# Queries kept past their stage, projection one part a slot, second product tile by tile from weights held on chip

### What is the reference?

```python
x = x + tanh(g_xattn[0]) * wkv(time_decay, time_first, layernorm(x), ctx)
x = x + tanh(g_ffn[0])   * bitlinear(gelu(bitlinear(layernorm(x), w1)), w2)
x = x + tanh(g_xattn[1]) * attention(layernorm(x), ctx, Wq, bq, Wkv, bkv, Wp, bp)
x = x + tanh(g_ffn[1])   * gated(layernorm(x), w1, w2, w3)

def attention(x, cond, ...):          # 16 heads of 32, 2048 queries, 2048 keys
    q = fq_sym((x @ Wq + bq) / sqrt(32), axis=-1)      # 8-bit rounding per row
    k = fq_sym(keys, axis=-1); v = fq_sym(values, axis=2)
    attn = fq_unsigned(softmax(q @ k.T))               # 8-bit rounding per row
    return (attn @ v) @ Wp + bp

def gated(x, w1, w2, w3):             # hidden size 1408, ternary weights
    return ((sigmoid(x @ t(w1).T) * (x @ t(w2).T)) @ t(w3).T)
```

### What was edited?

- The query tile (`g.queries`) and a buffer for all second-product weights (`g.down_home`, 1.4 MB) are allocated ahead of the second stage and live through the last one. The ring from which the second stage stores its queries lies in that buffer. The first tile's queries are loaded inside the second stage. `q_scratch` has the shape (tile, piece, 128, 512), so each of a tile's three stores writes one whole block; before it was (tile, group of heads, 96, 512) and each store wrote a third of four blocks. A load of queries now reads 32 rows of each of three blocks.
- The second stage no longer waits at its end for the query stores and the stores of x; the waits stand in the last stage before what needs them. The second-product weights come in one load at slot 16.
- `bp` is cut on POOL at the end of the second stage into three bfloat16 pieces, on partitions 0, 32 and 64; the bias product is bfloat16 instead of float32.
- The projection does one part in each of four slots, in the second half of the slot; before it did one in each half of two slots. Statistics, normalisation and turning of rows move by up to one slot. The scaling of `wp` by POOL moves from ahead of the first unit to slots 12 to 15.
- The second product runs all 11 steps for the second row tile of a pair, then all 11 for the first, over 9 slots that begin two slots earlier; each tile is finished and stored when its own product is done. Its loads, 88 of 128 KB, are gone, and the places for streamed weights hold first-product weights alone.

```diff
         wstep = t.sb("wstep", [P, 2, 3])
         moments, power = t.sb("moments", [P, NT, 2]), t.sb("power", [P, 1])
         wq, bias = t.sb("wq", [P, DC, D]), t.sb("bias", [P, D])
+        bp_rows, bp_piece, bp_cut = t.sb("bp_rows", [P, D]), t.sb("bp_piece", [P, D], BF16), t.sem("bp_cut")
         XC, XCT = t.sb("XC", [P, 2, D]), t.sb("XCT", [P, 2, DC, P])
-        QF, QP, QT = t.sb("QF", [P, D]), t.sb("QP", [P, 2, D], BF16), t.sb("QT", [P, GRP, DC, P], BF16)
+        QF, QP, QT = t.sb("QF", [P, D]), t.sb("QP", [P, 2, D], BF16), g.query_ring
...
         raw_in, tern_out = [t.sem(f"raw_in{k}") for k in range(RAWS)], [t.sem(f"tern_out{k}") for k in range(TERNS)]
-        v_in, q_out = [t.sem(f"v_in{k}") for k in range(VR)], [t.sem(f"q_out{k}") for k in range(GRP)]
+        v_in, g.q_out = [t.sem(f"v_in{k}") for k in range(VR)], [t.sem(f"q_out{k}") for k in range(GRP)]
+        g.queries_blank = t.sem("queries_blank")
+        g.queries_in = [t.sem(f"queries_in{k}") for k in range(4)]
         g.first_keys_in, g.keys_in = t.sem("first_keys_in"), [t.sem(f"keys_in{k}") for k in range(4)]
...
             sp.dma_start(bias[:], bq.rearrange("(a n) -> a n", a=1).broadcast_to([P, D])).then_inc(bq_in, 16)
-            sp.wait_ge(bp_blank, 1)
-            sp.dma_start(g.bp[0:1, :], bp.rearrange("(a n) -> a n", a=1)).then_inc(bp_in, 16)
+            sp.dma_start(bp_rows[:], bp.rearrange("(a n) -> a n", a=1).broadcast_to([P, D])).then_inc(bp_in, 16)
...
-                        sp.dma_start(q_scratch[m, :, piece * HD:(piece + 1) * HD, :],
-                                     QT[:, r].rearrange("p c r -> p (c r)")).then_inc(q_out[r], 16)
+                        sp.dma_start(q_scratch[m, piece], QT[:, r].rearrange("p c r -> p (c r)")).then_inc(g.q_out[r], 16)
                 m = n - VALUE + VR
                 if VR <= m < NT:
                     load_value(m)
+                if n == NT:
+                    sp.wait_ge(g.q_out[0], 48)
+                    for k in range(4):
+                        sp.dma_start(g.queries[0:3 * HD, 4 * k:4 * k + 4, :],
+                                     q_scratch[0, :, k * HD:(k + 1) * HD, :].rearrange("v d (h r) -> v d h r", h=4)
+                                     ).then_inc(g.queries_in[k], 16)
                 if n == NT + 1:
                     sp.wait_ge(h_summed, 4 * NT)
                     for h in range(HEADS // 4):
...
                 if KEPT <= m < NT:
                     sp.wait_ge(x_done, m + 1)
-                    sp.dma_start(x_scratch[:, m - KEPT, :], g.X[:, m, :]).then_inc(x_out, 16)
+                    sp.dma_start(x_scratch[:, m - KEPT, :], g.X[:, m, :]).then_inc(g.x_out, 16)
             sp.wait_ge(bp_in, 16)
-            for r in range(GRP):
-                sp.wait_ge(q_out[r], NT // GRP * 48)
             for i in range(TERNS):
                 sp.wait_ge(tern_out[i], SLICES // TERNS * 16)
-            sp.wait_ge(x_out, (NT - KEPT) * 16)
 
...
             pool.memset(power[:], -0.5).then_inc(powered, 1)
-            pool.memset(g.bp[:], 0.0).then_inc(bp_blank, 1)
+            pool.memset(g.bp[:].bitcast(U32), 0).then_inc(bp_blank, 1)
+            pool.wait_ge(bp_blank, 1)
+            pool.memset(g.queries[3 * HD:4 * HD].rearrange("p h r -> p (h r)").bitcast(U32), 0).then_inc(g.queries_blank, 1)
...
+            pool.wait_ge(centered, NT)
+            pool.wait_ge(bp_blank, 1)
+            pool.wait_ge(bp_in, 16)
+            for k in range(2):
+                nc.gpsimd.tensor_copy(bp_piece[:], bp_rows[:]).then_inc(bp_cut, 1)
+                pool.wait_ge(bp_cut, 3 * k + 1)
+                nc.gpsimd.tensor_copy(g.bp[32 * k:32 * k + 1, :], bp_rows[32 * k:32 * k + 1, :]).then_inc(bp_cut, 1)
+                pool.wait_ge(bp_cut, 3 * k + 2)
+                nc.gpsimd.tensor_tensor(bp_rows[:], bp_rows[:], bp_piece[:], ALU.subtract).then_inc(bp_cut, 1)
+                pool.wait_ge(bp_cut, 3 * k + 3)
+            nc.gpsimd.tensor_copy(g.bp[64:65, :], bp_rows[64:65, :]).then_inc(bp_cut, 1)
+            pool.wait_ge(bp_cut, 7)
...
 TURN_AT = NORM_AT + 3
+SCALE_AT = HEADS - DC
 PROJECT_AT = TURN_AT + 1
-GAIN_AT = PROJECT_AT + 3
-STATS_AT = GAIN_AT + 4
-NORMALIZE_AT = (WINDOW + 15, WINDOW + 19 - 16)
-X_TURN_AT = (WINDOW + 17, WINDOW + 21 - 16)
+GAIN_AT = PROJECT_AT + DC + 1
+STATS_AT = GAIN_AT + 2
+NORMALIZE_AT = (WINDOW + 14, WINDOW + 19 - 16)
+X_TURN_AT = (WINDOW + 16, WINDOW + 21 - 16)
 UP_AT = WINDOW + 24
-DOWN_AT = UP_AT + 2 * HC1 + 3
-PAIR = 8
-STEPS = 2 * PAIR - 2
+DOWN_AT = UP_AT + 2 * HC1 + 1
+DRAWS = 9
+FINISH_AT = (DOWN_AT + DRAWS, DOWN_AT + DRAWS // 2 + 1)
 XSCALE = 32.0
 HSCALE = 2 * XSCALE
-SLOTS = DOWN_AT + PAIR + (NT // GROUP - 1) * WINDOW + 2
-SPAN = 3 * HC1 + 1
-PLACES = 8
+SLOTS = DOWN_AT + DRAWS + (NT // GROUP - 1) * WINDOW + 3
+PLACES = 4
...
         wp = t.sb("wp", [P, DC, D])
-        QT = t.sb("QT", [P, HEADS, P], BF16)
...
         half_gate, power = t.sb("half_gate", [P, 1]), t.sb("power", [P, 1])
         X = g.X
+        DW = g.down_home
...
-            if not 0 <= grp < NT // GROUP or r >= PAIR - 1:
+            if not 0 <= grp < NT // GROUP or r >= DRAWS:
                 return []
-            step, count = 2 * r + half, 2 * HC1
-            return [(grp, i // 2, i % 2) for i in range(step * count // STEPS, (step + 1) * count // STEPS)]
...
+            return [(grp, 1 - n // HC1, n % HC1) for n in range(step * count // (2 * DRAWS), (step + 1) * count // (2 * DRAWS))]
+
+        def place(n, first=0, width=2 * D):
+
+            lo = n % PLACES * 2 * D + first
             return places[:, lo:lo + width]
...
             def load_queries(q, k):
 
-                if q:
-                    sp.wait_ge(scored, 2 * ((q - 1) * HEADS + 4 * k + 3) + 2)
+                sp.wait_ge(g.q_out[q % GRP], (q // GRP + 1) * 48)
+                sp.wait_ge(scored, 2 * ((q - 1) * HEADS + 4 * k + 3) + 2)
                 sp.dma_start(QT[0:3 * HD, 4 * k:4 * k + 4, :],
-                             q_scratch[q, k].rearrange("p (h r) -> p h r", h=4)).then_inc(qt_in[k], 16)
+                             q_scratch[q, :, k * HD:(k + 1) * HD, :].rearrange("v d (h r) -> v d h r", h=4)
+                             ).then_inc(qt_in[k], 16)
 
             def load_up(grp, j):
 
-                position = up_position(grp, j)
-                if position >= PLACES:
-                    sp.wait_ge(*used(position - PLACES + 1))
-                sp.dma_start(place(position, 0, 2 * D), up_scratch[j]).then_inc(w_in[position % PLACES], 16)
-
-            def load_down(grp, j):
-
-                position = down_position(grp, j)
-                sp.wait_ge(*used(position - PLACES))
-                sp.dma_start(place(position), down_scratch[:, j * D:(j + 1) * D]).then_inc(w_in[position % PLACES], 16)
-
-            for k in range(4):
-                load_queries(0, k)
+                n = grp * HC1 + j
+                if n >= PLACES:
+                    sp.wait_ge(upped, n - PLACES + 1)
+                else:
+                    sp.wait_ge(g.x_out, (NT - KEPT) * 16)
+                sp.dma_start(place(n), up_scratch[j]).then_inc(w_in[n % PLACES], 16)
...
+                if s == HEADS:
+                    for r in range(GRP):
+                        sp.wait_ge(g.q_out[r], NT // GRP * 48)
+                    sp.dma_start(DW[:], down_scratch).then_inc(dw_in, 16)
                 due = up_due(s + LOAD_AHEAD)
                 if due and due[2] == 0:
                     load_up(*due[:2])
-                for half in range(2):
-                    for grp, j, i in down_due(s + DOWN_AHEAD, half):
-                        if i == 0:
-                            load_down(grp, j)
                 q = tile_due(s, HEADS + 1)
                 if q is not None and q >= KEPT:
                     sp.wait_ge(stored[q % KEPT], 16)
+                    sp.wait_ge(g.x_out, (NT - KEPT) * 16)
                     sp.dma_start(X[:, q % KEPT, :], x_scratch[:, q - KEPT, :]).then_inc(x_in[q % KEPT], 16)
-                grp = at_slot(s, DOWN_AT + PAIR - 1, WINDOW, NT // GROUP)
-                if grp is not None:
-                    for q in range(grp * GROUP, grp * GROUP + GROUP):
-                        sp.wait_ge(final, q + 1)
+                for i in (1, 0):
+                    grp = at_slot(s, FINISH_AT[i] + 1, WINDOW, NT // GROUP)
+                    if grp is not None:
+                        q = grp * GROUP + i
+                        sp.wait_ge(final, grp * GROUP + 2 - i)
                         sp.dma_start(out[:, q, :], X[:, q % KEPT, :]).then_inc(stored[q % KEPT], 16)
             for k in range(KEPT):
...
 
                 i = u % HEADS
                 if u == 0 and half == 0:
-                    pe.wait_ge(blank, 1)
-                if half == 0 and i % 4 == 0:
-                    pe.wait_ge(qt_in[i // 4], u // HEADS * 16 + 16)
+                    pe.wait_ge(g.queries_blank, 1)
+                if half == 0 and i % 4 == 0 and u < HEADS:
```

(127 more changed lines are left out.)

7 lines of the change are left out of this document (4 added, 3 removed).

### What did one profiled run look like?

One profiled execution on the slowest core, in us unless ns is written; L12 is line 12 of the kernel. 1 busy time (PEld: TensorE's weight loads), 2 busy tenths in 40 slices (PEclk: granted clock), 3 DMA queues, 4 the chain that ended last, 5 costly groups with the idle time before them and its releaser, 6 DMA issues.

```text
span 1477.2 us, 26013 instructions
## 1 busy us (share of the span) xinstructions
PE 1156.4 (78%) x8944; PEld 627.0 (42%) x8944; DVE 1233.1 (83%) x2172; ACT 993.8 (67%) x1249; POOL 834.0 (56%) x868
## 2 busy tenths in 40 slices
PE   2788884699997188788788778778878888887886
PEld 1344442355553023234444444444444443553554
DVE  5899996678885299999989998998999998999711
ACT  3869975879994167766766765775766776676622
POOL 5445541111110267777876876776777777777731
PEclk9899996799999556668989999988998997999999
DMA  7655736514557355555656656656666756657633
GB/s 284 235 171 171 217 91 222 185 52 141 143 161 261 112 179 184 167 179 187 216 184 207 206 184 206 199 184 202 208 189 204 226 179 209 212 183 225 216 99 103
DMA packets 288741, 272.65 MB, mean 185 GB/s; under 512 B 59745, under 2 KB 226657, under 8 KB 285794
## 3 DMA queue, kind: packets, MB, share of 16 engines
q1 hardware_dynamic: 276642, 266.67, 56.9%
q10 hardware_dynamic: 11968, 4.33, 1.1%
HBM read 174.33 MB, written 96.60 MB: 183 GB/s over the span
## 4 chain that ended last, share of the span: by engine, by line
POOL 20%; issue 15%; PE 14%; DVE 12%; DMA 3%; ACT 1%; SPq 0%; POOLq 0%; DVEq 0%; ACTq 0%
POOL at_ET L1626 15%; DVE at_SS L1532 8%; PE at_pM L1448 3%; DVE at_EW L1541 3%; PE at_pS L1412 3%; PE at_pG L1479 3%; PE at_pG L1492 2%; POOL at_nbias L1617 2%; DMA at_EP<-e_scratch 2%; PE at_pO L1425 1%; POOL at_HT L1667 1%; PE at_pM L1447 1%; DMA e_scratch<-at_EW 1%; POOL at_ON L1635 1%; POOL at_OT L1675 0%
## 5 line engine op out<-in xcount | busy, mean ns | idle before, releaser
L1717 ACT ACTIVATE at_E<-at_SS,at_nbias 128x2048 uint8<-128x2048 f32 x256 | 512.6, 2002 | 274.1 <-POOL at_nbias L1617 273.8
L1532 DVE TENSOR_SCALAR_CACHE_REDUCE at_SS<-at_pS,NQS 128x1024 f32<-128x1024 f32 x512 | 634.7, 1267 | 48.4 <-PE at_pS L1412 47.9
L1626 POOL CAST at_ET<-at_EP 128x2048 f16<-128x2048 uint8 x256 | 483.7, 1890 | 39.6 <-DMA at_EP<-e_scratch 30.9
L1412 PE MATMUL at_pS<-KT,at_QT 128*128 128x512 bf16 x1024 | 357.8, 436 | 84.5 <-DVE at_SS L1532 56.5
L1425 PEld LDWEIGHTS at_pO<-VI,at_ET 128*128 128x128 f16 x4096 | 168.7, 99 | 226.7 <-POOL at_ET L1626 172.2
L1425 PE MATMUL at_pO<-VI,at_ET 128*128 128x32 f16 x4096 | 183.4, 180 | 102.1 <-POOL at_ET L1626 82.4
L1479 PE MATMUL at_pG<-X 128*128 128x256 f16 x1408 | 205.1, 275 | 16.0 <-DVE VM L1561 13.4
L1541 DVE STREAM_TRANSPOSE at_EW<-at_E 128x512 uint32<-128x512 uint32 x256 | 181.0, 707 | 17.5 <-DMA e_scratch<-at_EW 8.8
L1479 PEld LDWEIGHTS at_pG<-X 128*128 128x128 f16 x1408 | 134.6, 98 | 105.8 <-issue 38.6
L1617 POOL TENSOR_SCALAR at_nbias<-at_low 128x1 f32<-128x1 f32 x256 | 73.5, 287 | 181.6 <-DVE at_SS L1532 171.8
L1412 PEld LDWEIGHTS at_pS<-KT,at_QT 128*128 128x128 bf16 x1024 | 72.3, 101 | 162.8 <-DVE at_SS L1532 87.4
(11 more groups left out here) (210 smaller groups left out, 1691.1 us busy)
## 6 DMA issues: line engine op xcount, KB each, us to landing
e_scratch<-at_EW SPq DMA_DIRECT2D x256, 256.0 KB, 2.1
at_EP<-e_scratch SPq DMA_DIRECT2D x256, 256.0 KB, 3.1
X<-up_scratch SPq DMA_DIRECT2D x88, 256.0 KB, 3.3
fq_raw<-in_w SPq DMA_DIRECT2D x24, 704.0 KB, 5.6
VI<-in_w SPq DMA_DIRECT2D x16, 1024.0 KB, 6.5
X<-down_scratch SPq DMA_DIRECT2D x88, 128.0 KB, 2.9
kt_scratch<-mx_KTS SPq DMA_DIRECT2D x16, 512.0 KB, 4.9
KT<-kt_scratch SPq DMA_DIRECT2D x16, 512.0 KB, 9.0
```

Of the source, the lines that this page charges most:

```text
L1412: ins = nc.tensor.matmul(pS[:, half, 512 * w:512 * w + 512], QT[:, i, :], g.KT[:, head_of(u), lo:lo + 512], start=True, stop=True)
L1532: nc.vector.tensor_scalar(SS[:, u % RING, half * HALF:(half + 1) * HALF], pS[:, half, :], g.NQS[:, q, h:h + 1], None, ALU.mult, ALU.min, a ...
L1626: nc.gpsimd.tensor_copy(ET[:, r].rearrange("p g k (a j) -> p g k a j", a=4), EP[:, r].bitcast(U8).rearrange("p (a g j k) -> p g k a j", a= ...
L1717: nc.scalar.activation(E[:, u % 2, :], SS[:, u % RING, :], ACT.Exp, bias=nbias[:, h:h + 1], scale=-1.0, accum_out=total[:, q % 2, h:h + 1] ...
```

### What were the times without the change?

| | before |
|---|---|
| time, median of 3 runs | 1482.06 us (1480.99 to 1482.55) |
| the profiled execution's own time | 1478.97 us |
| its span in the trace | 1477.2 us |
| busy share of the span: PE, DVE, ACT, POOL | 78%, 83%, 67%, 56% |
| mean granted clock of TensorE | 0.886 of full speed |
| last instructions of the second stage to the first score | about 475 to 501 us |
| read from HBM, written to HBM | 174.33 MB, 96.60 MB |

### What was predicted before the run?

VectorE was taken to set the pace of attention's steady slots, with idle time also at the hand-over. Gains of 18 us (hand-over), 13 (steady slots) and 2 (tail) make 33 us: 1449 us, range 1430 to 1465.

### What happened to the run time?

Change in run time: -6.1%.

| | before | after |
|---|---|---|
| time, median of 4 runs each | 1482.3 us (1480.99 to 1483.42) | 1391.6 us (1391.3 to 1392.94) |
| ratio, 95% interval | 1 | 0.939 [0.9374, 0.9406] |
| span in the trace | 1477.2 us | 1389.7 us |
| VectorE busy | 1233.1 us, 83% | 1232.0 us, 89% |
| read from HBM | 174.33 MB | 164.50 MB |

The kernel is 90.7 us faster, nearly three times the forecast 33 us. VectorE works as long as before to within 1.1 us, so nearly all of the 87.5 us that the span lost are idle time of VectorE. Most of it lay in two places, the hand-over and the steady slots; a third, smaller one is the end: from the start of VectorE's last eviction to the end of the span it is 84.9 us before and 76.5 after.

The account below looks back on a forecast made before the run.

Parts of the forecast that it names:

- the hand-over: From the second stage to attention: slow query stores and a stall behind weight scaling go, 18 us gained in sum.
- the steady gain: Attention's steady slots: spread projection, bfloat16 bias and longer second product cut TensorE peaks, 13 us counted of 14 to 18.
- its end: Tail of the attention stage: one row tile is finished and stored early, 2 us gained.
- a third of the 37.5 us: Steady attention slots: this share of VectorE's idle time for scores comes back, 12 us in 600.
- the bigger load: Attention: the single 1.4 MB load of second-product weights stalls the weight exchange; part of the slower case, 1487 us, chance 0.04.
- The second product over nine slots for seven cuts peaks: Steady attention slots: spreading second-product matmuls lowers TensorE's peaks, within the 13 us counted for these slots.
- the stores and the end of the stage: Hand-over: whole-block query stores of 1.4 MB take 4 us, waits go; the first score's 26.03 us idle shrinks by 15.
- the stall behind the weights' scaling: Hand-over: four projection-weight scalings leave the head of GpSimd's stream, so VectorE loses its 6.6 us stall.
- what comes back later: About slot 16 of attention: the scalings and the 1.4 MB load of second-product weights return, costing some 3 us.
- The assumption that four outermost blocks keep the stores on few transfer engines: Hand-over: the old query-store shape uses few engines, 96 GB/s; whole pieces should go at some 400 GB/s.
- The way to a slower kernel that it named: Attention's 16 tiles: three-run query loads delay the weight exchange by 3 us each, the big load stalls it: 1487 us, chance 0.04.

### Why was the prediction wrong?

- The measured outcome is 90.7 us less, 1482.3 to 1391.6 us, outside the forecast of 1430 to 1465 us. The direction was right. The failed step is the size of the steady gain: the prediction counted 13 us for the slots of the attention stage and 2 for its end. In the traces the stretch from VectorE's first eviction to its last is 60 us shorter (889.8 to 829.9), of which some 4 belong to the hand-over, so 56 us stand against the 13; the end after the last eviction is 8.5 us shorter (84.9 to 76.5), against the 2. Two mechanisms made most of the 56; the prediction named one and saw nothing of the other.
- **The main cause: TensorE's bursts no longer hold up VectorE, which paces the stage.** VectorE's busy time did not move (1233.1 and 1232.0 us), its idle time fell by 86 us, and of that 41 us are waits for scores of the attention (47.9 to 6.5 us over the span). The prediction reasoned that a third of the 37.5 us of idle time before the evictions in 600 us would come back. Nearly all did: 4.1 us were left. With two projection parts a slot put back in the changed kernel, 24 us were lost again (1418.6 us, the wait back at 25.5 us in 600); with the float32 bias product as well, 31 us (1424.5 us). What the bfloat16 bias product is worth by itself is not shown: the intervals of these two runs overlap, and the slots of the burst take 21.2 us a window in both.
- Why nearly all of it and not a third: a row tile's projection is eight matmuls of about 0.62 us, two a part. TensorE works in program order and the scores of the next half stand behind them. With one part a slot TensorE's slot takes 3.08 us without idle time, and VectorE's own work in a slot 3.0 to 3.3; with two parts TensorE's takes 4.03 against VectorE's 3.34, with the float32 bias too 5.02 against 3.21, and VectorE waited 0.60 and 1.81 us there. So the cost of a burst in this kernel is the excess of TensorE's slot over VectorE's, and once it is within VectorE's slot it is nothing and does not shrink by a share. The slots before could be read from the timeline before: slots 9 to 11, 26 and 27 of each window of 32 took 21.2 us and take 17.1 now, 4.1 us a window, 33 us in eight windows. The forecast took a share of an average instead.
- TensorE's granted clock is part of how long a burst is, and the prediction left it out. Its mean over 600 us in the attention was 0.94 before and is 0.99 after. Before, the slot with both the start of the second product and the turning of a row tile took 5.55 to 6.22 us in five windows at 0.50 to 0.58 of full speed, and 3.99 us at 0.87 with as many matmuls. In the run with two projection parts a slot the clock fell to a mean of 0.67 in the slot ahead of the burst in all six windows after 700 us, and that slot took 5.1 us where it takes 3.54 at 1.00; the kernel after had this in two of six windows. So part of the 24 us is the clock, about 6 us as an estimate (four windows more, 1.56 us each). In the run with the whole projection put back the clock was at 1.00 in these slots, so its 31 us hold no such fall.
- **The cause it did not see: SyncE waited for free places ahead of the exchange stores.** The prediction priced the removed loads of second-product weights at nothing, and even had the bigger load as a danger. With the second product and its streamed weights put back the kernel lost 23 us. Of this, 17 us are the streaming: with the same old order and the weights on chip it took 1400.0 us, with streamed weights 1416.3. It is not the traffic: the same 88 loads of 128 KB into places that nothing reads took 1396.6 us. What costs is one long wait in each second product: first- and second-product weights shared eight places, and the first-product load for the next pair had to wait until TensorE was done with second-product weights, 26.6 us in six waits between 600 and 1300 us, against 2.5 us with the weights on chip. In the trace a transposed tile was ready at 1077.02 us and its store was issued at 1080.97, because SyncE, which works through its list in order, stood before such a load until 1079.32; the store after it came at 1083.10, and VectorE waited 0.73 us for that one and GpSimd 4.50 us for its transfer. In the page before, this stood in the row of the transpose into at_EW, 8.8 us of idle time ended by "DMA e_scratch<-at_EW" over the span, which the prediction did not use; GpSimd's unpacking waited for its transfer there too, 4.3 us at one such place, after SyncE had issued nothing from 1005.70 to 1010.78.
- "The second product over nine slots for seven cuts peaks" was held to be part of the same gain. Its order and slots alone, with the weights on chip, are worth some 6 us, with intervals that overlap (0.943 [0.9395, 0.9464] and 0.939 [0.9374, 0.9406]), and not by cut peaks: the slots are as long with the old order (105.0 and 105.3 us a window), and the difference in the traces is at the end, 82.3 us for 76.5 after the last eviction. The theory made after the result, that this part brought 20 us since the old order begins after three light slots at half the granted clock, missed too: the clock did fall from 1.00 to 0.50 in that run and VectorE stayed busy through it; in that run the turning of rows stood one slot ahead of the product.
- Moving normalisation and the turning of rows one slot earlier and the gain two slots later, which the prediction did not count, was worth 9 us (1451.9 to 1459.2 us when put back on top of the old projection and second product). Before, the turning met the start of the second product in one slot, at half the clock, and VectorE waited 1.6 us there in each window; with the three steps put back that wait was back at 1.59 us. That the turning does it, and not the other two steps, is read from this wait and was not tested alone.
- **The hand-over came out close to the forecast.** Forecast: 15 us from the stores and the end of the stage, 6.6 us from the stall behind the weights' scaling, less 3 for what comes back later, 18 in all. With only the hand-over left changed the kernel was 22 us faster (ratio 0.9849 [0.9816, 0.9882]). In the trace TensorE starts 19 us earlier, against the 15; the 6.6 us stall is gone, and some 3 us come back by the 32nd unit. The assumption that four outermost blocks keep the stores on few transfer engines holds: 96 GB/s at two tenths busy with that shape, 375 to 425 GB/s at nine tenths with one whole block. The Trainium skill, "DMA: Bandwidth & Descriptors", section "Why a DMA increments its semaphore by 16 and not by 1", has the rule: a transfer is split over the largest number up to 16 that divides the slowest dimension of both sides, which makes 4 of 16 engines of 4 blocks and 128 rows. The trace agrees with that rule: 96 is 0.23 of 415 GB/s, about a quarter.
- The way to a slower kernel that it named, query loads whose outermost dimension is three, was not seen to cost anything: VectorE's wait for the exchange fell from 7.8 to 0.2 us between 600 and 1300 us, and with the old projection and the streamed weights put back beside these query loads it was 8.6 us, close to the 7.8 before.
- The parts, each measured by putting it back: hand-over 22, projection with its bias 31, second product 23, moved slots 9 us. They make 85 of 90.7 us. The other 5 us are shared between projection and second product, which cost 59 us put back together and 54 one by one; that is within the intervals. Each part was measured in one surrounding only, the first and the last with the other parts absent.

### What carries over to other kernels?

When an engine is busy 92% of the time and paces the stage, write down slot by slot how long the feeding engine's slot is and how long the pacing one's: here all of the excess was lost, and spreading the burst until it fitted gave nearly all of it back. Take the feeding engine's times at the granted clock of that very slot. Then look at the issuing engine as an engine of its own: a wait for a free buffer in its list delays every transfer behind it, which shows as a wait for another transfer somewhere else. Look at the shape of a store where a stage ends on it: here four outermost blocks went at 96 GB/s, and whole blocks at some 400.

### What did the runs show of the hardware that was not expected?

- 11 MB more of loads in the attention stage, on queues that were 65% busy without them and 69% with them, changed nothing that could be measured (1396.6 against 1400.0 us); one wait of up to 4.5 us for a free place in each second product, in SyncE's order, went with 17 us.
- TensorE's granted clock fell to half, 1.2 of 2.4 GHz, without the engine standing still: in the kernel before it was 1.00 while the engine was busy for 1.84 us of 3, then 0.70 and 0.50 in the next two stretches, busy for 1.45 and 1.84 us. It was at 1.00 again at 1003 us, after the second product had begun. The Trainium skill, "TensorE: Matmul & The Clock Gate", section "Part 1: The HAM clock gate", names these two states of the gate, half rate and full rate; the trace agrees, as the fractions between them are means of stretches in which the level changed. In these runs a fall of the clock cost where it made TensorE's slot longer than VectorE's, and not elsewhere: with the old order of the second product and the weights on chip VectorE had no idle time in stretches of 3 us at 0.56 and 0.50, and in the kernel before it waited 1.99 us for scores until 1002.96 us, with TensorE busy for all of the 3 us from 1000 us on at 0.53.
